# First attention of a two-layer decoder: values on column tiles, norms on ACT, adjacency summed in PSUM

## The chip, the cores and the metric

The kernel runs on one core of one Trainium2 chip. The metric is the device time of one execution in microseconds; the time before is the median of three runs, 707.44 us (707.2 to 707.47).

## The reference

Two decoder layers on x of 4 x 256 x 256. The change touches the first two additions of the first layer: attention with 16 heads of 16 columns and a bias by distance, and a "cross attention" that mixes the normalised x with a sparse adjacency made from a context. After them come an expert layer with a shared expert, and the second layer, which are left as they are.

```python
q, k, v = proj(Wq, bq), proj(Wk, bk), proj(Wv, bv)      # [B, 16, 256, 16]
scores = einsum('bhqd,bhkd->bhqk', q, k) / sqrt(16)
scores = where(causal, -inf, scores) + alibi
out = einsum('bhqk,bhkd->bhqd', softmax(scores), v)
attn = out.transpose(0, 2, 1, 3).reshape(B, S, E) @ Wo.T + bo

sim = ...                                # from the context alone, [B, 256, 256]
threshold = top_k(sim, 76)[..., -1:]
A = sigmoid(sim) * (sim >= threshold)
A = (A + swapaxes(A, -1, -2)) * 0.5
xattn = (1.0 - gamma) * norm(x) + gamma * A

x = x + attn
x = x + xattn
x = x + ffn(norm(x))                     # router, 8 experts, shared expert
```

## The kernel before

Each engine has its own list of instructions, and semaphores join them. After norms and the projections of q, k and v comes one loop over steps n = 0 to 63, and five more as a tail: b, h = divmod(n, 16) is the batch and the head. I call n mod 16 the place. The loop's order is written by hand. In step n, POOL multiplies q by a mask of the head's 16 rows into one of four buffers `qm` (L527); TensorE makes the scores (L1445, L1446) in one of three banks; VectorE adds the bias, finds the extreme of each row and writes `pr` (L825, L827); ACT makes the exponentials and their sums `psums` (L1177); TensorE, three steps later, turns the probabilities by three transposes (L1453), ACT evicts them to `prT`, and TensorE, five steps later, makes the values: three matmuls of 16 columns each with `prT` as the stationary operand (L1462 to L1466). The scores of a step wait for its `qm`, and for VectorE's work on the step three before.

VectorE finds the 76th largest value of each row of `sim` by MAX8 and MATCH_REPLACE8 (`topk_parts`, places 0 to 13, in the first batch from 4), then the threshold `mask` (place 14) and the product with 1 + tanh (`adj`, place 15).

What follows the last head of batch b is spread over later steps: a part with offset o stands in step 16(b + 1) + o (`batch_at`), so offsets 0 to 15 are places of the next batch and 16 and up of the one after it. `EPILOGUE` lists VectorE's parts; each stands ahead of its step's scores work. Before the change:

```python
EPILOGUE = ((7, "heads"), (10, "low"), (11, "adjacency"), (12, "residual"), (13, "statistics"), (15, "norm"),
            (16, "add norm"), (17, "add adjacency"), (18, "statistics"), (21, "third norm"))
...
for offset, stage in ((8, heads_transposed), (9, adjacency_transposed), (10, heads_out)):
```

"heads" takes the reciprocal `prec` of the sums (L767) and scales the values into `on`; `heads_transposed` turns `on`, ACT copies it rounded to `oh`, "low" makes the rest `ol`, and `heads_out` (L1358 to L1360) multiplies by the last attention weight in three products of split operands (`awh`, `awl`). `adjacency_transposed` turns `adj` (L1427), and VectorE adds `adj` to it (`adj_sum`). Then VectorE adds the projection to x, takes statistics (L677), POOL makes the reciprocal root `rstd` (`roots_of`), VectorE normalises, adds the normalised x times `gam`, adds the adjacency (L792), takes statistics again and normalises into `xn`, which TensorE turns for the expert layer.

After the loop the last batch's epilogue stands between the four parts of the shared expert (`shared_up`, `shared_gate`, `shared_hidden`), then the router's logits, `shared_down` (L1482), and the experts. SP's queue issues transfers in order: the expert weights `gu` (8 of 1 MB), `sd` (0.5 MB, the shared expert's second weight) and `dn`. `sim`, `qm` and the context lie in memory over the end of `gu`: its last three loads therefore wait for the last projection (`wo_ready`) and the last sum of the adjacency (`adj_summed`), L402, with `sd` behind them at L403.

Of the kernel before, what the change touches and what calls it, by code (L numbers as in the profile page):

```python
# [33 lines left out]
NSLOT = T + NEXP - 1  # L34
HALF = B * S // 2
# [26 lines left out]
def decoder(nc, a, sorted_in, sorted_out, out):  # L62
    ctx = ExitStack()
    with ctx:
# [12 lines left out]
        def sem(name):  # L77
# [21 lines left out]
        rstd = sb("rstd", [P, 2, TB])  # L99
        bcol = sb("bcol", [P, 4])  # L100
# [12 lines left out]
        at_gu_tail = cursor[0] - 3 * K * 2 * FI * 4  # L113
# [8 lines left out]
        v = sb("v", [P, T, E])  # L122
        awh = sb("awh", [P, 4, K, E], F32R)
        awl = sb("awl", [P, 4, K, E], F32R)
        alibi = sb("alibi", [P, H0, S])
        at_raw = cursor[0]
        aw = sb("aw", [P, 4, K, E])
        cursor[0] = at_raw
        on = sb("on", [P, TB, E])
        oh = sb("oh", [P, K, S], F32R)  # L130
        ol = sb("ol", [P, K, S], F32R)
        adj = sb("adj", [P, TB, S])
        pr = sb("pr", [P, PR, 3 * P])
        prT = sb("prT", [P, 2, 3 * P])
# [4 lines left out]
        adj_sum = sb("adj_sum", [P, TB, S])  # L139
        brow = sb("brow", [P, 2, E])  # L140
# [9 lines left out]
        qm = sb("qm", [P, QM, S])  # L150

# [134 lines left out]
        o_out, oT_ready, oh_ready, ol_ready, wo_ready = (sem(n) for n in ("o_out", "oT_ready", "oh_ready", "ol_ready", "wo_ready"))  # L286
        epi_step, topk_step, tanh_ready, adj_ready, adjT_ready, adj_summed, mask_step = (
            sem(n) for n in ("epi_step", "topk_step", "tanh_ready", "adj_ready", "adjT_ready", "adj_summed", "mask_step"))
# [60 lines left out]
        def norm_bank(n):  # L349
# [4 lines left out]
        EPILOGUE = ((7, "heads"), (10, "low"), (11, "adjacency"), (12, "residual"), (13, "statistics"), (15, "norm"),  # L354
                    (16, "add norm"), (17, "add adjacency"), (18, "statistics"), (21, "third norm"))
# [19 lines left out]
        def _(sp):  # L375
# [5 lines left out]
            for w in range(4):  # L381
                sp.dma_start(aw[:, w, :, :], a["aw"][w].rearrange("(k p) n -> p k n", p=P)).then_inc(aw_in[w], 16)
# [6 lines left out]
            for e in range(NEXP - 3):  # L389
                sp.dma_start(gu[:, e], a["gu"][e].rearrange("(k p) n -> p k n", p=P)).then_inc(gu_in, 16)  # L390
# [75 lines left out]
        def _(pool):  # L466
# [21 lines left out]

            def root(n, slot):
                pool.wait_ge(var_ready, n + 1)  # L490
                pool.tensor_tensor(rstd[:, slot], ve[:, slot], mhalf[:], ALU.pow).then_inc(rstd_ready, 1)
# [5 lines left out]
            for w in range(4):  # L497
# [19 lines left out]
            def roots_of(b, n):  # L517
                pool.wait_ge(var_ready, b * 2 + B + 1 + n)
                pool.tensor_tensor(rstd[:, 0], ve[:, 0], mhalf[:], ALU.pow).then_inc(rstd_ready, 1)

            for n in range(STEPS + TAIL):
                b, h = divmod(n, H0)
                if n < STEPS:
                    if h == 0:
# [3 lines left out]
                                       headmask[:, h % HB:h % HB + 1].broadcast_to([P, S]), ALU.mult)\  # L528
# [142 lines left out]
        def _(dve):  # L671
# [56 lines left out]
            for b in range(B):  # L728
                if b + 1 < B:
                    low_part(b + 1, b + 1)  # L730
                if b < B - 1:
                    topk_parts(TOPK_DONE[0] * b // (B - 1), TOPK_DONE[0] * (b + 1) // (B - 1))
                dve.wait_ge(v_ready, b + 1)
                dve.tensor_tensor(v[:, TB * b:TB * b + TB, :], ps[2][:].rearrange("p (t e) -> p t e", t=TB),
                                  brow[:, 0:1, :].broadcast_to([P, TB, E]), ALU.add).then_inc(v_out, 1)
# [10 lines left out]
            def reached_threshold(b):  # L746

                at = (TOPK - 1) % 8
                dve.wait_ge(topk_step, (b + 1) * TOPK_LINKS)
                for t in range(TB):  # L750
# [4 lines left out]
            def sparse_adjacency(b):  # L755

                dve.wait_ge(mask_step, b + 1)
                dve.wait_ge(tanh_ready, b + 1)
                dve.scalar_tensor_tensor(flat(adj[:]), flat(tanh_sim[:]), 1.0, flat(mask[:]), ALU.add, ALU.mult)\
                    .then_inc(adj_ready, 1)  # L760

            def epilogue(b, part, link):

                xb = x[:, ds(b * TB, TB), :]
                if part == "heads":
                    dve.wait_ge(p_ready, b * H0 + H0)
                    link(dve.reciprocal(prec[:], psums[:, b % 2]))  # L767
                    dve.wait_ge(pv_ready, b * H0 + H0)
                    dve.tensor_tensor(on[:].rearrange("p t (h d) -> p (t h) d", h=H0),
                                      ps[4 + b % 2][:].rearrange("p (a d) -> p a d", d=D0),  # L770
                                      flat(prec[:]).unsqueeze(2).broadcast_to([P, TB * H0, D0]),
                                      ALU.mult).then_inc(o_out, 1)
                elif part == "low":
                    dve.wait_ge(oh_ready, b + 1)
                    dve.tensor_tensor(flat(ol[:]), ps[7][:], flat(oh[:]).bitcast(F32), ALU.subtract).then_inc(ol_ready, 1)
                elif part == "adjacency":
                    dve.wait_ge(adjT_ready, b + 1)
                    dve.tensor_tensor(flat(adj_sum[:]), ps[4 + b % 2][:], flat(adj[:]), ALU.add)\
                        .then_inc(adj_summed, 1)
# [1108 lines left out]
```

## Time and profile before

| | |
|---|---|
| median of three runs | 707.44 us (707.2 to 707.47) |
| the profiled execution itself | 703.94 us |
| its span | 702.0 us, mean granted TensorE clock 0.991 |
| TensorE busy | 664.7 us, 95% |
| VectorE busy | 329.2 us, 47% |
| ACT busy | 282.4 us, 40% |
| POOL busy | 243.7 us, 35% |

The shares are means over the whole kernel, whose stages have different limits; the first attention is the stretch from about 36 to 160 us. PE is TensorE's matmuls, PEld its weight loads, DVE VectorE, ACT ScalarE, POOL GpSimd and SP the engine that issues most transfers; "idle before" a group is what its engine waited ahead of it, with what ended the wait. The granted clock is a share of 2.4 GHz. A line such as L825 is a line of the kernel before.

### The profile page before, as it was taken

How to read it: one execution, taken by the hardware profiler on the slowest of the kernel's cores; microseconds unless marked ns; L12 is line 12 of the kernel's file. 1: busy time of each engine (PE TensorE's matmuls, PEld its weight loads, DVE VectorE, ACT ScalarE, POOL GpSimd, SP SyncE). 2: the span in 40 equal slices, each digit the busy share in tenths (PEclk: the TensorE clock that was granted, in tenths of full speed). 3: DMA queues.
4: the chain of work that ended last, by engine and by line, in shares of the span. 5: the costliest groups of instructions: out<-in, count | busy, mean ns of one | idle time of the engine just before them, and what ended most of it. 6: DMA issues, size and time to landing. Idle time of an engine off the chain costs nothing.

```text
span 702.0 us, 11094 instructions
## 1 busy us (share of the span) xinstructions
PE 664.7 (95%) x3950; PEld 565.4 (81%) x3950; DVE 329.2 (47%) x956; ACT 282.4 (40%) x612; POOL 243.7 (35%) x240
## 2 busy tenths in 40 slices
PE   8989999998789999987999999999999999988997
PEld 6978979897555666676898889888888888888997
DVE  5989999985411111172111121212121212289898
ACT  6588677852412222154333333333333333620431
POOL 5067543510220000166457353443444412333311
PEclk9999999998999999999999999999999999999999
DMA  8450000003921111024101010101100004000001
GB/s 266 187 173 2 2 1 2 2 1 139 362 100 30 46 45 46 31 61 161 57 23 39 22 37 23 58 23 37 37 22 0 0 1 135 30 1 1 1 16 46
DMA packets 25050, 39.81 MB, mean 57 GB/s; under 512 B 3184, under 2 KB 17712, under 8 KB 24880
## 3 DMA queue, kind: packets, MB, share of 16 engines
q1 hardware_dynamic: 24240, 37.17, 16.0%
q0 software_dynamic: 768, 2.10, 0.9%
q8 instruction: 25, 0.41, 0.2%
q14 instruction: 17, 0.14, 0.1%
HBM read 33.23 MB, written 6.03 MB: 56 GB/s over the span
## 4 chain that ended last, share of the span: by engine, by line
PE 77%; DVE 12%; ACT 3%; POOL 3%; issue 3%; DMA 1%; DVEq 0%; POOLq 0%; ACTq 0%
PE banks L1358 12%; PE banks L1360 12%; PE banks L1359 12%; PE banks L1569 7%; PE banks L1674 4%; PE banks L1663 4%; PE banks L1585 4%; PE banks L1453 2%; PE banks L1446 2%; PE banks L1732 2%; PE banks L1675 2%; PE banks L1664 2%; PE banks L1445 2%; DVE xn L686 2%; PE banks L1466 1%
## 5 line engine op out<-in xcount | busy, mean ns | idle before, releaser
L950 DVE TENSOR_TENSOR masked<-banks,decay 128x768 f32<-128x768 f32 x32 | 30.6, 957 | 152.7 <-PE banks L1664 152.7
L604 POOL TENSOR_TENSOR square_sum<-square_sum,squares 128x512 f32<-128x512 f32 x32 | 41.1, 1285 | 130.1 <-ACT squares L1276 130.1
L1358 PE MATMUL banks<-xh,wh 128*128 128x512 f32 x192 | 78.1, 407 | 1.4 <-DVE xl L696 1.4
L1360 PE MATMUL banks<-xh,wl 128*128 128x512 f32 x192 | 75.1, 391 | 0.0
L1359 PE MATMUL banks<-xl,wh 128*128 128x512 f32 x192 | 75.0, 390 | 0.0
L527 POOL TENSOR_TENSOR qm<-qT,headmask 128x256 f32<-128x256 f32 x64 | 39.7, 624 | 51.0 <-PE banks L1446 50.9
L1569 PE MATMUL banks<-gu,xgT 128*128 x120 | 54.2, 594 | 1.8 <-ACT xgT L1210 1.8
L957 DVE SCALAR_TENSOR_TENSOR heads<-gd,banks 128x512 f32 (+1 forms) x32 | 22.0, 688 | 63.6 <-PE banks L1675 63.6
L1276 ACT ACTIVATE squares<-banks 128x512 f32<-128x512 f32 x32 | 19.1, 598 | 64.5 <-DVE heads L957 64.5
L1358 PEld LDWEIGHTS banks<-xh,wh 128*128 128x128 f32 x192 | 36.2, 188 | 7.9 <-DVE xl L696 1.7
L1360 PEld LDWEIGHTS banks<-xh,wl 128*128 128x128 f32 x192 | 36.0, 188 | 8.1
L1569 PEld LDWEIGHTS banks<-gu,xgT 128*128 128x128 f32 x120 | 22.6, 190 | 24.6 <-issue 24.0
L1359 PEld LDWEIGHTS banks<-xl,wh 128*128 128x128 f32 x192 | 36.2, 189 | 6.4
L1358 PE MATMUL banks<-vh,xh 128*128 128x256 f32 x128 | 37.7, 294 | 1.1 <-ACT vd L1270 1.1
L1446 PE MATMUL banks<-kT,qm 128*128 128x256 f32 x128 | 38.2, 380 | 0.0
L1674 PE MATMUL banks<-masked,vd 128*128 128x256 f32 x128 | 38.2, 380 | 0.0
L1663 PE MATMUL banks<-qd,kd 128*128 128x256 f32 x128 | 38.1, 379 | 0.0
L1177 ACT ACTIVATE pr<-pr,nmax 128x128 f32<-128x128 f32 x64 | 25.5, 399 | 29.2 <-DVE nmax L827 29.1
L899 DVE TENSOR_TENSOR rh<-banks,rgate 128x512 f32<-128x512 f32 x15 | 10.4, 691 | 57.2 <-PE banks L1578 36.8
L1359 PE MATMUL banks<-vl,xh 128*128 128x256 f32 x128 | 36.2, 283 | 0.0
L1360 PE MATMUL banks<-vh,xl 128*128 128x256 f32 x128 | 36.2, 282 | 0.0
L1453 PE MATMUL banks<-ident,pr 128*128 128x128 f32 x192 | 32.0, 276 | 3.8 <-ACT prT L1184 3.4
(276 smaller groups left out, 1834.1 us busy)
## 6 DMA issues: line engine op xcount, KB each, us to landing
gu<-in_gu SPq DMA_DIRECT2D x8, 1024.0 KB, 9.7
head_raw<-in_heads SPq DMA_DIRECT2D x16, 384.0 KB, 3.0
dn<-in_dn SPq DMA_DIRECT2D x8, 512.0 KB, 9.6
v_raw<-in_vpairs SPq DMA_DIRECT2D x8, 256.0 KB, 2.6
wo<-in_wo SPq DMA_DIRECT2D x1, 2048.0 KB, 7.7
sorted_in<-zero_row SPq DMA_DIRECT2D x15, 128.0 KB, 3.5
xg<-sorted_in SPq DMA_DIRECT2D x15, 128.0 KB, 2.2
sorted_out<-yb SPq DMA_DIRECT2D x15, 128.0 KB, 1.7
```

What stands on the lines that cost most here:

```text
L527: pool.tensor_tensor(qm[:, n % QM, :], qT[:, h // HB, ds(b * S, S)], headmask[:, h % HB:h % HB + 1].broadcast_to([P, S]), ALU.mult)\
L604: pool.tensor_tensor(square_sum[:, half], square_sum[:, half], squares[:, half], ALU.add)\
L950: dve.tensor_tensor(masked[:, p], banks[:, 4:6, 0:S + P], decay[:, ds(h, 1), :].broadcast_to([P, TB, S + P]), ALU.mult).then_inc(masked_re ...
L1358: pe.matmul(dst, lh, rh, start=first, stop=False)
L1359: pe.matmul(dst, lh, rl, start=False, stop=False)
L1360: return pe.matmul(dst, ll, rh, start=False, stop=last)
L1446: pe.matmul(bank[:, P:3 * P], qm[:, n % QM, P:2 * P], kT[:, h // HB, ds(b * S, S)], start=True, stop=True).then_inc(s_ready, 1)
L1453: last = pe.transpose(ps[2 + n % 2][:, i * P:(i + 1) * P], pr[:, n % PR, i * P:(i + 1) * P], ident[:])
L1569: last = pe.matmul(ps[1 + 4 * (j % 2) + bank][:], xgT[:, j % 2, k, :], gu[:, ds(e, 1), k, bank * FI:(bank + 1) * FI], start=(k == 0), stop ...
L1585: last = pe.matmul(ps[4][:, 0:E], rhT[:, j % 2, m, :], dn[:, ds(e, 1), m, :], start=(m == 0), stop=(m == FB - 1))
L1663: pe.matmul(ps[4 + j][:, 0:S], kd[:, i, c0:c0 + P], qd[:, i, c0:c0 + S], start=True, stop=True)
L1674: pe.matmul(ps[6 + p][:, j * S:(j + 1) * S], vd[:, t, i * D1:(i + 1) * D1], masked[:, p, j, 0:S], start=True, stop=False)
```

## The change

- The heads of a half of E are taken in the order `TURN`, and the values come four heads at a time (`values(g)`, after every fourth step): the values of even or odd heads, with zeros between them (`v_even`, `v_odd`, written in halves on VectorE), are the stationary operand in tiles of 32 columns, the probabilities stream, and the result stands turned, [E, S]. `prT` gets eight buffers.
- The sums can't be applied per row then. VectorE's reciprocal ("sums", offset 3), POOL's `spread_sums` over the 16 columns of each head (offset 4), TensorE's `sums_spread` (transposes, offset 8), ACT's copy `spread_out` (offset 9), and VectorE's "heads" (offset 10), a product with the values, take the place of "heads", `heads_transposed`, `oT_high` and "low".
- The output projection is four FP32 matmuls with the unsplit weight `awo`; the split of that weight on ACT and POOL goes.
- `adj` and its transpose are summed in PSUM by matmuls with the identity; "add adjacency" reads the bank. Threshold and product are one operation per tile; POOL adds 1 to the tanh (place 12).
- The two norms become ACT passes with scale and bias (`blend`, offset 15, and `third_norm`, offset 21); the scale holds 1 + `gam` times `rstd`, made by POOL in `roots_of`.
- Four `gu` loads instead of three wait, now for `adj_added`, as `qm`, `prT` and `v_odd` lie in their place.

```diff
+LATE = 4
+NG = 4
+TURN = (0, 2, 4, 6, 1, 3, 5, 7)
...
-        EPILOGUE = ((7, "heads"), (10, "low"), (11, "adjacency"), (12, "residual"), (13, "statistics"), (15, "norm"),
-                    (16, "add norm"), (17, "add adjacency"), (18, "statistics"), (21, "third norm"))
+        EPILOGUE = ((3, "sums"), (10, "heads"), (13, "residual"), (13, "statistics"), (17, "add adjacency"),
+                    (18, "statistics"))
...
             sp.wait_ge(wo_ready, B)
-            sp.wait_ge(adj_summed, B)
-            for e in range(NEXP - 3, NEXP):
+            sp.wait_ge(adj_added, B)
+            for e in range(NEXP - LATE, NEXP):
                 sp.dma_start(gu[:, e], a["gu"][e].rearrange("(k p) n -> p k n", p=P)).then_inc(gu_in, 16)
             sp.dma_start(sd[:], a["sd"].rearrange("(f p) n -> p f n", p=P)).then_inc(sd_in, 16)
...
             def roots_of(b, n):
                 pool.wait_ge(var_ready, b * 2 + B + 1 + n)
-                pool.tensor_tensor(rstd[:, 0], ve[:, 0], mhalf[:], ALU.pow).then_inc(rstd_ready, 1)
+                step(pool.tensor_tensor(rstd[:, 0], ve[:, 0], mhalf[:], ALU.pow))
+                if n == 0:
...
+                    step(pool.tensor_tensor(rstd[:, 0], rstd[:, 0], gam[:, 1:2].broadcast_to([P, TB]), ALU.mult))
+                    pool.tensor_tensor(coef[:, 0], rstd[:, 0], ones[:, 0:TB], ALU.add)
+                step(pool.tensor_tensor(coef[:, 1], mv[:, 0, :, 0], rstd[:, 0], ALU.mult))
+                pool.tensor_tensor(coef[:, 1], zero_row[:, 0:TB], coef[:, 1], ALU.subtract).then_inc(rstd_ready, 1)
+
+            def spread_sums(b):
...
+                pool.wait_ge(sums_ready, 2 * b + 1)
+                pool.tensor_tensor(on[:].rearrange("p t (h d) -> p (t h) d", d=D0),
+                                   flat(prec[:]).unsqueeze(2).broadcast_to([P, TB * H0, D0]),
+                                   ones[:, 0:1].unsqueeze(2).broadcast_to([P, TB * H0, D0]), ALU.mult).then_inc(sums_ready, 1)
 
             for n in range(STEPS + TAIL):
                 b, h = divmod(n, H0)
+                if batch_at(n, 4) is not None:
+                    spread_sums(batch_at(n, 4))
+                if h == 12 and n < STEPS:
+                    pool.wait_ge(tanh_ready, b + 1)
+                    pool.tensor_scalar(tanh_sim[:], tanh_sim[:], 1.0, None, ALU.add).then_inc(sig_ready, 1)
...
                 for t in range(TB):
-                    last = dve.tensor_scalar(mask[:, t, :], sim[:, ds(b * TB + t, 1), :], top8[:, b * TB + t, at:at + 1], None,
-                                             ALU.is_ge)
-                last.then_inc(mask_step, 1)
...
+                    last = dve.scalar_tensor_tensor(adj[:, t, :], sim[:, b * TB + t, :], top8[:, b * TB + t, at:at + 1],
+                                                    tanh_sim[:, t, :], ALU.is_ge, ALU.mult)
+                last.then_inc(adj_ready, 1)
...
+                if part == "sums":
                     dve.wait_ge(p_ready, b * H0 + H0)
...
+                    dve.reciprocal(prec[:], psums[:, b % 2]).then_inc(sums_ready, 1)
+                elif part == "heads":
...
+                    dve.tensor_tensor(flat(oT[:]), ps[4 + b % 2][:], flat(oT[:]), ALU.mult).then_inc(o_out, 1)
...
+                    dve.scalar_tensor_tensor(xb, ps[4 + b % 2][:].rearrange("p (t e) -> p t e", t=TB), gam[:, 3:4], xb,
+                                             ALU.mult, ALU.add).then_inc(adj_added, 1)
...
+            def blend(b):
...
+                act.wait_ge(rstd_ready, b * 2 + B + 1)
+                for t in range(TB):
+                    last = act.activation(x[:, b * TB + t, :], x[:, b * TB + t, :], ACT.Identity, scale=coef[:, 0, t:t + 1],
+                                          bias=coef[:, 1, t:t + 1])
+                last.then_inc(blended, 1)
...
             shared_gate(0)
-            oT_high(B - 1)
             high_part(2 * B - 2, B - 2)
-            for i in range(1, FB):
-                shared_gate(i)
+            blend(B - 1)
+            shared_gate(1)
+            third_norm(B - 1)
+            shared_gate(2)
+            shared_gate(3)
...
                 for i in range(TB):
+                    pe.matmul(bank[:, i * S:(i + 1) * S], ident[:], adj[:, i, :], start=True, stop=False)
                     for j in range(TB):
...
+                        last = pe.matmul(bank[:, (i * TB + j) * P:(i * TB + j + 1) * P], adj[:, j, i * P:(i + 1) * P], ident[:],
+                                         start=False, stop=(j == TB - 1))
...
+            def values(g):
+
+                b, k, odd = g // 4, g // 2 % 2, g % 2
+                pe.wait_ge(pT_out, NG * (g + 1))
...
+                vb, bank = (v_even, v_odd)[odd], ps[4 + b % 2]
+                for q0, t, part in ((0, 0, slice(0, 2 * P)), (P, 1, slice(2 * P, 3 * P))):
+                    for u in range(NG):
+                        c0 = k * P + u * 2 * D0
+                        last = pe.matmul(bank[u * 2 * D0:(u + 1) * 2 * D0, k * S + q0:(k + 1) * S],
+                                         vb[:, b * TB + t, c0:c0 + 2 * D0], prT[:, (NG * g + u) % (2 * NG), part],
+                                         start=(t == 0 and not odd), stop=(t == 1 and odd == 1))
+                last.then_inc(pv_ready, 1)
...
-                if 5 <= n < STEPS + 5:
-                    values(n - 5)
+                if 5 <= n < STEPS + 5 and (n - 5) % NG == NG - 1:
+                    values((n - 5) // NG)
...
-                for offset, stage in ((8, heads_transposed), (9, adjacency_transposed), (10, heads_out)):
+                for offset, stage in ((8, sums_spread), (11, heads_out), (11, adjacency_transposed)):
...
-            heads_transposed(B - 1)
+            sums_spread(B - 1)
+            heads_out(B - 1)
             adjacency_transposed(B - 1)
             pe.wait_ge(sh_ready, 1)
             transpose_norm(2 * B - 2, B - 2)
-            heads_out(B - 1)
             shared_up(1)
```

## Rows read from the trace of the kernel before

**Rows 1.** VectorE's groups by form, 36:160 us: count, busy, ns, idle.

```profile
L825 DVE CUSTOM_DVE_ANT_0 pr<-banks,alibi 128x128 f32<-128x128 f32 x64 | 18.2, 284 | 7.4 <-PE banks L1446 6.1 <-DVE gam L744 0.6
```

**Rows 2.** VectorE's timeline: start us, us, engine, line, operation, tiles, count.

```profile
55.32 0.27 DVE L825 CUSTOM_DVE_ANT_0 pr<-banks,alibi 128x128 f32<-128x128 f32 x1
...
73.90 0.34 DVE L767 RECIPROCAL prec<-psums 128x32 f32<-128x32 f32 x1
...
84.36 0.29 DVE L825 CUSTOM_DVE_ANT_0 pr<-banks,alibi 128x128 f32<-128x128 f32 x1
...
97.58 0.28 DVE L825 CUSTOM_DVE_ANT_0 pr<-banks,alibi 128x128 f32<-128x128 f32 x1
...
98.80 0.27 DVE L825 CUSTOM_DVE_ANT_0 pr<-banks,alibi 128x128 f32<-128x128 f32 x1
...
100.13 0.28 DVE L825 CUSTOM_DVE_ANT_0 pr<-banks,alibi 128x128 f32<-128x128 f32 x1
...
116.31 0.29 DVE L825 CUSTOM_DVE_ANT_0 pr<-banks,alibi 128x128 f32<-128x128 f32 x1
...
117.66 0.74 DVE L677 BATCH_NORM_STATS2 stats<-x 128x6 f32<-128x256 f32 x2
...
118.84 0.29 DVE L825 CUSTOM_DVE_ANT_0 pr<-banks,alibi 128x128 f32<-128x128 f32 x1
...
119.40 0.75 DVE L708 MAX8 top<-work 128x8 f32<-128x256 f32 x2
...
122.76 0.69 DVE L759 SCALAR_TENSOR_TENSOR adj<-tanh_sim,mask 128x512 f32<-128x512 f32 x1
...
146.92 0.29 DVE L825 CUSTOM_DVE_ANT_0 pr<-banks,alibi 128x128 f32<-128x128 f32 x1
```

**Rows 3.** TensorE's timeline, place 10 of the second batch.

```profile
78.00 0.63 PE L1427 MATMUL banks<-ident,adj 128*128 128x128 f32 x4
...
78.47 0.39 PE L1445 MATMUL banks<-kT,qm 128*128 128x128 f32 x2
...
79.13 0.49 PE L1453 MATMUL banks<-ident,pr 128*128 128x128 f32 x3
...
79.46 0.29 PE L1462 MATMUL banks<-v,prT 128*128 128x16 f32 x2
...
80.05 0.36 PE L1358 MATMUL banks<-awh,oh 128*128 128x256 f32 x1
```

**Rows 4.** TensorE's weight loads, a 64-row matmul between 128-row ones.

```profile
594.72 0.29 PEld L1754 LDWEIGHTS banks<-ex,ctx 64*128 64x128 f32 x2 [0.33 <-issue]
```

**Rows 5.** Groups by line, POOL, 36 to 160 us.

```profile
L510 POOL TENSOR_TENSOR suh<-shared_raw,ones 128x512 fp32r<-128x512 f32 x2 | 2.1, 1040 | 0.0
...
L527 POOL TENSOR_TENSOR qm<-qT,headmask 128x256 f32<-128x256 f32 x64 | 39.7, 624 | 51.0 <-PE banks L1446 50.9
```

**Rows 6.** ACT's timeline, passes with a scale per row.

```profile
183.15 3.30 ACT L1202 ACTIVATE xn<-xn,score 128x256 f32<-128x256 f32 x8
```

**Rows 7.** SP's queue, its transfer's landing, VectorE's timeline, 167 to 174 us.

```profile
167.87 1.41 SPq L402 DMA_DIRECT2D gu<-in_gu  x3
...
169.32 0.55 SPq L403 DMA_DIRECT2D sd<-in_sd  x1
...
sd<-in_sd SPq DMA_DIRECT2D x1, 512.0 KB, 11.1
...
172.89 0.74 DVE L792 SCALAR_TENSOR_TENSOR x<-adj_sum,gam,x 128x512 f32<-128x512 f32 x1
```

**Rows 8.** TensorE's timeline; windows: PE, PEld, DVE, ACT, POOL busy, clock, DMA, GB/s.

```profile
178.00:179.00 1.00, 0.00 (x0) 0.00 (x0) 0.38 (x1) 0.98 (x3) 0.00 (x0) 1.00 1.10 354
...
184.51 8.81 PE L1482 MATMUL banks<-sd,hT 128*128 128x256 f32 x32
...
185.00:186.00 1.00, 1.00 (x3) 0.75 (x3) 0.86 (x4) 1.00 (x4) 0.00 (x0) 0.50 1.10 349
...
299.83 7.14 PE L1482 MATMUL banks<-sd,hT 128*128 128x256 f32 x32 [1.46 <-issue]
```

More of the change, by code:

```diff
@@ L486, in _ @@
                 .then_inc(span_ready, 1)
+            for half, dst in ((1, v_even), (0, v_odd)):
+                pool.memset(dst[:].rearrange("p t (i s d) -> p (t i) s d", s=2, d=D0)[:, :, half, :], 0.0).then_inc(consts, 1)
             def root(n, slot):
@@ L496, in _ @@
             root(3, 1)
-            for w in range(4):
+            for w in range(3):
                 pool.wait_ge(awh_ready, w + 1)
@@ L762, in epilogue @@
+                last.then_inc(adj_ready, 1)
             def epilogue(b, part, link):
                 xb = x[:, ds(b * TB, TB), :]
-                if part == "heads":
+                if part == "sums":
                     dve.wait_ge(p_ready, b * H0 + H0)
[L767 to L779, printed above, removed]
+                    dve.reciprocal(prec[:], psums[:, b % 2]).then_inc(sums_ready, 1)
+                elif part == "heads":
+                    dve.wait_ge(sums_turned, b + 1)
+                    dve.wait_ge(pv_ready, (b + 1) * H0 // NG)
+                    dve.wait_ge(o_out, 2 * b + 1)
+                    dve.tensor_tensor(flat(oT[:]), ps[4 + b % 2][:], flat(oT[:]), ALU.mult).then_inc(o_out, 1)
@@ L834, in _ @@
                 elif h == H0 - 2:
-                    reached_threshold(b)
-                else:
                     sparse_adjacency(b)
             epilogue(B - 1, "heads", link)
-            epilogue(B - 2, "third norm", link)
-            epilogue(B - 1, "low", link)
             shared_hidden(0)
             low_part(2 * B - 2, B - 2)
-            for part in ("adjacency", "residual", "statistics", "norm", "add norm"):
+            for part in ("residual", "statistics"):
                 epilogue(B - 1, part, link)
@@ L850, in _ @@
             shared_hidden(2)
-            epilogue(B - 1, "third norm", link)
             shared_hidden(3)
@@ L1164, in shared_gate, with spread_out, third_norm @@
                 act.activation(gate[:, i % 2, :], ps[shared_banks(i)[0]][:], ACT.Silu).then_inc(sgate_ready, 1)
+            def blend(b):
[4 more added lines that the diff above has]
+                last.then_inc(blended, 1)
+            def spread_out(b):
+                act.wait_ge(sums_turned, b + 1)
+                act.activation(flat(oT[:]), ps[7][:], ACT.Copy).then_inc(o_out, 1)
+            def third_norm(b):
+                act.wait_ge(rstd_ready, b * 2 + B + 2)
+                for t in range(TB):
+                    last = act.activation(xn[:, b * TB + t, :], x[:, b * TB + t, :], ACT.Identity, scale=rstd[:, 0, t:t + 1],
+                                          bias=coef[:, 1, t:t + 1])
+                last.then_inc(xn_ready, TB)
             for n in range(STEPS + TAIL):
@@ L1472, in _ @@
             pe.wait_ge(sim_out, B)
+            pe.wait_ge(consts, 3)
             def shared_down(half):
```

129 lines of the change are left out of this document (61 added, 68 removed).

## The prediction, made before the result was known

> **What bounds the kernel now.** I read the profile in this order: the groups by line inside the first attention (36 to 160 us), then VectorE's and TensorE's timelines there, then the queue of transfers and TensorE's windows from 160 to 205 us. Of the 124 us of the loop over 64 heads, VectorE's first score operation waited 7.4 us in all, 6.1 of it for TensorE [rows 1]: VectorE is the engine that is nearly never free. TensorE is close behind: a step is 0.66 for the scores, 0.33 for turning the probabilities and 0.59 for the values, 1.6 us [rows 3], so 16 steps and their epilogue of about 3 us make 29 us, where a batch takes 30.6 to 32. After the loop TensorE goes on nearly without a break to the end, so a delay there goes to the end one to one.
>
> I measure the loop by the start of a batch's head 12 (steps 12, 28, 44, 60): 55.32, 84.36, 116.31 and 146.92 [rows 2], three rounds of 29.04, 31.95 and 30.61 us.
>
> **The change, part by part.**
>
> *VectorE.* Per batch it loses the low part, the sum of the adjacency, "add norm" and the two normalisations, and the threshold with its product becomes one pass of 0.7. At 0.69 for a pass over 512 columns [rows 2] that is about 4 us of a batch. Taken alone it would be worth 12 us. It is not, because of what now stands between the engines.
>
> *Values.* Four heads go in eight matmuls instead of twelve. 384 score columns take 0.66 [rows 3], so 256 columns cost 0.44 and 128 cost 0.22, each in two equal passes. The trace shows no two matmuls at once, so I bound the group: one after the other it is 4 x (0.44 + 0.22) = 2.64 us; all four tiles at once, 0.66. I take that a tile's second pass runs beside the next tile's first, since TensorE starts matmuls in order and the two passes of one matmul stand next to each other: five passes of 0.22 and four of 0.11, 1.54 us. To that comes the change of tile shape. Where a 64-row matmul stands between 128-row ones, the weight loads sat idle 0.33 us ahead of it [rows 4]; I add that once per group: 1.87 (bounds 0.99 and 2.97), beside 4 x 0.59 = 2.36 now.
>
> On that idle the Trainium skill (TensorEngine Tiling (Array Packing), Key Properties) says that a change of tiling mode drains TensorE, and the 0.33 agrees with it. The same section lets different tiles run loads and matmuls in parallel, and the page TensorE: Matmul & The Clock Gate (Measured speedup vs the span model) has 2.38 times for three column tiles; no run so far shows it, and by it a group would lie near the low bound.
>
> *TensorE's epilogue.* The output projection becomes four FP32 matmuls, 4 x 0.44 = 1.76. The adjacency becomes two of 256 and four of 128 columns, another 1.76, where four transposes took 0.47 [rows 3]. Both stand at place 11 (place = step modulo 16).
>
> *The ring.* Place 3 on VectorE makes the reciprocal (0.34). POOL's spread stands at place 4 ahead of that step's qm and waits for it. Queued behind it on POOL is qm, TensorE's scores wait for qm, and everything of TensorE waits behind the scores. POOL normally runs up to four steps ahead, and now it stands there until VectorE arrives. So one round is a chain with no slack:
> - VectorE from head 12 to the reciprocal: five steps with top-k, of 1.22 or 1.33, mean 1.28; two bare ones of 0.56; three passes of 0.7 (residual, the fused threshold, add adjacency), two statistics of 1.18 [rows 2], and the 0.34. Five are places 12, 13, 0, 1, 2: 6.40 + 1.12 + 2.1 + 2.36 + 0.34 = 12.32.
> - POOL: a pass over 512 with a broadcast operand, 1.04, and qm, 0.62 [rows 5], with handovers 1.9.
> - TensorE from the scores of place 4 to those of place 12: 9 x 0.66 + 8 x 0.33 + two times four transposes 0.94 + 1.76 + 1.76 = 13.04, and two groups of values, 3.74. Handing over, 0.2.
>
> Sum 31.2. The second round has slightly more top-k, 31.4 against 31.95: -0.55. The third has less, 30.9 against 30.61: +0.3. The first has no epilogue of a batch before it (3.76 less on VectorE, 0.47 less on TensorE, 1.2 more top-k): 28.2 against 29.04, -0.85. Together -1.1 us: VectorE's 4 us per batch become waits, at place 4 for POOL and at places 4 to 12 for TensorE.
>
> *Ahead of head 12.* The fourth weight split leaves POOL and no epilogue is under way; of the 6.1 us waited for TensorE [rows 1] a part falls here: gain 0 to 2, I take 1.0.
>
> *ACT and POOL else.* Blend and third norm are four passes of 256 columns, 3.30/8 = 0.41 each [rows 6], 1.6 us per batch; ACT waits for rstd with the next exponential behind it, but VectorE's and TensorE's waits of the ring cover that. If the cover went, it would be 1.6 per batch. The tanh's "+ 1" on POOL (at most 1.04 by [rows 5]) waits at place 12 for the tanh of place 8; four steps cover it. The memsets ahead of the first root run while POOL waits for x. The values' eviction in two halves costs VectorE about 0.1 per batch, inside the 1.0 above.
>
> *After the loop: the late weights.* SP used to go on at 167.87, when the last output projection was done. Now it waits for the last add adjacency, which stood at 172.89 and took 0.74 [rows 7]: 173.63. What the shorter path to the projection gains ahead of it, I give back to POOL's four further small operations, ACT's pass and the gate queued between. Behind SP's wait stand four gu instead of three, then sd. sd was issued at 169.32 and took 11.1: landed at 180.4; TensorE wanted it at 184.51 [rows 7, 8], so 4.1 us of slack. Now it comes 5.8 later by the wait, and one more MB at 349 GB/s [rows 8] is 3.0: 189.2. TensorE starts the shared down projection 4.7 us later (bounds 2 and 8: by 3 us either way on the wait). Up to 4.1 us of its own delay in the tail hide under that.
>
> *The clock.* At place 3 TensorE stands idle some 4.5 us in each round (its scores of place 3 need only VectorE's place 0, the next need POOL). Rows go both ways: an idle stretch at 178 to 179 kept the clock, and the sparse stretch before 184 was followed by 0.50 at 185 [rows 8], that is 1.2 instead of 2.4 GHz. The price is in one line: the same 32 matmuls took 8.81 us there and 7.14 later [rows 8], 1.67. Three falls would be 5.0, none 0; with rows for both I take half, 2.5.
>
> Sum: -1.0 - 1.1 + 4.7 + 2.5 = +5.1 us. The profiled execution itself took 703.94 us; against it that is 709.0. The median of the timed runs is 707.44, so I forecast 712.5.
>
> **The rivals.**
> - *All four column tiles at once.* For it: different tiles write different partitions. Against: the two passes of one tile stand between. A group is 0.88 cheaper, six times in the rounds and once in the tail: -6.2, so 706.3. This is the mechanism of the two pages named above.
> - *No overlap at all.* A group is 1.1 dearer, seven times: +7.7, so 720.2. For it: no row shows an overlap.
> - *VectorE's relief comes through (faster).* If qm of place 4 is there when TensorE wants it, the ring is open, and a round is VectorE's own work: 12.32 + 8 x 1.28 + 2 x 0.7 = 24.0, and some 2 us idle as now, 26 instead of 31 to 32; the first about 24. That is -16, no clock fall; with -1.0 and the tail's +4.7, 695. It decides from the point where POOL gets the reciprocal 2 us before TensorE reaches place 4. Against it: VectorE carries add adjacency and statistics at places 1 and 2, just ahead of the reciprocal.
> - *The tail hides the late weights.* If the last add adjacency comes as early as the projection did, only the added MB stays, and 4.1 of slack hides it: 707.8, no change.
>
> **How the numbers follow.** What a measurement of this kernel can tell from no change is 0.2%, 1.4 us. Forecast 0.46 (its own range 708.9 to 717: clock 0 to 5, tail 2 to 8), all tiles at once 0.16, no overlap 0.20, relief through 0.13, tail hidden 0.05. Faster: the relief, half of the first rival and a little of the forecast's low end (both tail and clock cheap), 0.27; same: the rest of the first and the last rival, 0.11; slower 0.62. The range goes from 700 (between relief and the first rival) to 721 (no overlap).
>
> **What would show it.** In the profile after: POOL's spread at each place 4 waiting for the reciprocal, and TensorE idle for 4 us or more ahead of the scores of place 4; VectorE's waits for TensorE's scores grown from 6.1 to 20 us or more; head 12 of the four batches 28, 31 and 31 us apart. A group of values takes 1.5 to 1.9 us from its first matmul to the next scores, with column tiles in its form. The gu transfers are issued about 173, and TensorE's first sd matmul waits for a transfer. Wrong would be: VectorE still without waits in the loop (then the relief came through), sd landed before TensorE comes to it, or values at 1 us or 3 us.

## The result, and the profile after

The changed kernel takes 720.01 us (median of four runs, 719.04 to 721.1) against 707.32 for the kernel before beside it: ratio 1.0187, interval 1.0168 to 1.0205. It is 12.7 us slower. The direction was forecast, and the time lies in the stated range, close to its upper end; but the forecast was 5.1 us, 7.6 too few.

Where the time went is read by cutting both spans (702.0 and 718.8 us) at VectorE's heads 12, at its last head and at TensorE's first matmul with an expert's weights:

| stretch | before | after | difference | forecast |
|---|---|---|---|---|
| start to head 12 | 55.32 | 55.04 | -0.3 | -1.0 |
| first round | 29.04 | 31.49 | +2.5 | -0.85 |
| second round | 31.95 | 33.69 | +1.7 | -0.55 |
| third round | 30.61 | 32.96 | +2.4 | +0.3 |
| price of the clock, all rounds | | in the rounds above | | +2.5 |
| last head 12 to last head 15 | 5.59 | 5.82 | +0.2 | 0 |
| last head to the first expert matmul | 51.4 | 57.9 | +6.4 | +4.7 |
| from there to the end | 498.1 | 501.9 | +3.8 | 0 |

The last stretch holds the same program in both. In this profile of the changed kernel the clock fell once in it, at 658.9 us; in that of before it did not, nor in another execution of the changed kernel (below), where the stretch took 499.5. The profiled execution of before was itself 3.4 under its median. So of the 12.7 us, 6.5 lie in the loop and 6.4 in the tail. The -0.3 ahead of head 12 says little: in seven other profiles of kernels with nearly the same start it came at 54.6 to 55.8 us, and in one (e3, below) at 62.3.

VectorE's group over the loop, which answers to [rows 1]: the idle time ahead of its first score operation rose from 7.4 to 22.9 us, 21.1 of it for TensorE.

```profile
L839 DVE CUSTOM_DVE_ANT_0 pr<-banks,alibi 128x128 f32<-128x128 f32 x64 | 18.0, 282 | 22.9 <-PE banks L1483 21.1 <-DVE x L807 0.9 <-DVE gam L775 0.7
```

The three rounds of the changed kernel as windows (us; then PE, PEld, DVE, ACT, POOL busy with counts; granted clock, DMA share, GB/s). VectorE was busy 26.2, 30.3 and 28.5 us in the rounds of before; here it has 10.4 us less to do in all, and each round is longer:

```profile
55.04:86.53 31.49, 26.22 (x195) 19.49 (x185) 23.37 (x120) 22.99 (x85) 21.83 (x28) 0.95 0.01 2
86.53:120.22 33.69, 27.27 (x206) 20.06 (x205) 26.31 (x125) 24.54 (x87) 15.77 (x28) 0.95 0.00 1
120.22:153.18 32.96, 27.27 (x206) 20.51 (x205) 24.98 (x117) 24.44 (x87) 15.93 (x28) 0.95 0.01 1
```

The waits of the loop (who waits for whom: us in total, times, longest). POOL's spread waits for the reciprocal, TensorE's scores for POOL, VectorE for TensorE:

```profile
POOL on L539 <- DVE prec L792: 23.2, 3, 8.8
DVE pr L839 <- PE banks L1483: 21.1, 14, 2.7
PE banks L1490 <- ACT prT L1214: 12.5, 13, 1.5
PE banks L1482 <- POOL qm L554: 8.3, 4, 2.9
```

VectorE's timeline, answering to the heads 12 and the reciprocal of [rows 2]: in the second round the reciprocal ends 13.82 us after head 12 begins, and the next head 12 comes 19.87 us after that. The last line is the last add adjacency.

```profile
86.53 0.29 DVE L839 CUSTOM_DVE_ANT_0 pr<-banks,alibi 128x128 f32<-128x128 f32 x1 [2.70 <-PE banks L1483]
...
100.02 0.33 DVE L792 RECIPROCAL prec<-psums 128x32 f32<-128x32 f32 x1
...
120.22 0.29 DVE L839 CUSTOM_DVE_ANT_0 pr<-banks,alibi 128x128 f32<-128x128 f32 x1 [2.71 <-PE banks L1483]
...
181.44 0.74 DVE L807 SCALAR_TENSOR_TENSOR x<-banks,gam,x 128x512 f32<-128x512 f32 x1
```

POOL behind that reciprocal: the spread, then four qm, two additions of the bias to x and the root of the second statistics, without a gap to 106.35.

```profile
100.43 1.04 POOL L539 TENSOR_TENSOR on<-prec,ones 128x512 f32<-128x512 f32 x1 [7.66 <-DVE prec L792]
101.42 1.19 POOL L554 TENSOR_TENSOR qm<-qT,headmask 128x256 f32<-128x256 f32 x2
102.57 0.73 POOL L561 TENSOR_TENSOR x<-x,brow 128x256 f32<-128x256 f32 x1
103.25 1.19 POOL L554 TENSOR_TENSOR qm<-qT,headmask 128x256 f32<-128x256 f32 x2
104.39 0.73 POOL L561 TENSOR_TENSOR x<-x,brow 128x256 f32<-128x256 f32 x1
105.09 0.71 POOL L528 TENSOR_TENSOR rstd<-ve,mhalf 128x2 f32<-128x2 f32 x1
...
106.15 0.20 POOL L534 TENSOR_TENSOR coef<-zero_row,coef 128x2 f32<-128x2 f32 x1
```

TensorE's timeline, answering to [rows 3] and [rows 8]. A group of values is 0.78 us from its first matmul to the next scores (71.06 to 71.84). At place 4 TensorE is idle 2.87 us for qm. At place 11 the projection and the adjacency hold it from 115.88 to 119.36. After the loop its first matmul with sd waits 2.46 us for the transfer.

```profile
71.06 0.86 PE L1504 MATMUL banks<-prT,v_odd 128*32 128x256 f32 x16
71.84 0.49 PE L1482 MATMUL banks<-kT,qm 128*128 128x128 f32 x2
...
102.09 0.49 PE L1482 MATMUL banks<-kT,qm 128*128 128x128 f32 x2 [2.87 <-POOL qm L554]
...
103.98 1.51 PE L1504 MATMUL banks<-prT,v_odd 128*32 128x256 f32 x16
105.42 0.70 PE L1482 MATMUL banks<-kT,qm 128*128 128x128 f32 x2
...
115.88 1.89 PE L1473 MATMUL banks<-awo,oT 128*128 128x256 f32 x8
117.61 0.59 PE L1462 MATMUL banks<-adj,ident 128*128 128x256 f32 x2
...
119.36 0.39 PE L1482 MATMUL banks<-kT,qm 128*128 128x128 f32 x2
...
196.36 9.68 PE L1523 MATMUL banks<-sd,hT 128*128 128x256 f32 x32 [2.46 <-DMA sd<-in_sd]
```

The granted clock in two windows of one microsecond, the idle stretch of place 3 to 4 and the work behind it (columns as above): the clock fell to 0.50 in each round, at 61.5, 102.5 and 136.6 us, for 3.4 us each time.

```profile
99.00:100.00 1.00, 0.22 (x3) 0.00 (x0) 1.00 (x6) 0.53 (x3) 0.00 (x0) 1.00 0.00 0
...
103.00:104.00 1.00, 1.00 (x8) 0.47 (x7) 0.55 (x3) 0.00 (x0) 1.00 (x3) 0.50 0.00 0
```

SP's queue, answering to [rows 7]; it goes on when the add adjacency of 181.44 (above) has ended:

```profile
182.27 2.15 SPq L408 DMA_DIRECT2D gu<-in_gu  x4
184.46 0.53 SPq L409 DMA_DIRECT2D sd<-in_sd  x1
```

### The profile page after: what moved, and what is told of

It reads as the page before. It is cut to its first block, busy times and chain, and to the rows that moved or that the text cites. A ratio compares the mean times of both kernels' runs of the same rounds, so it can differ in the third digit from the quotient of the medians.

```text
span 718.8 us, 10897 instructions
## 1 busy us (share of the span) xinstructions
PE 656.0 (91%) x3838; PEld 534.9 (74%) x3838; DVE 314.6 (44%) x928; ACT 289.2 (40%) x627; POOL 256.3 (36%) x273
## 4 chain that ended last, share of the span: by engine, by line
PE 64%; DVE 14%; issue 9%; POOL 5%; ACT 4%; DMA 3%; SPq 1%; POOLq 0%; ACTq 0%; DVEq 0%
PE banks L1392 10%; PE banks L1394 10%; PE banks L1393 10%; PE banks L1610 6%; PE banks L1715 4%; PE banks L1704 4%; PE banks L1626 4%; PE banks L1523 2%; PE banks L1773 2%; DVE xn L713 2%; PE banks L1716 2%; PE banks L1705 2%; DMA sd<-in_sd 2%; POOL qm L554 1%; DVE work L738 1%
## 5 line engine op out<-in xcount | busy, mean ns | idle before, releaser
L1490 PEld LDWEIGHTS banks<-ident,pr 128*128 128x128 f32 x192 | 23.2, 145 | 28.2 <-ACT pr L1207 23.3
L1482 PE MATMUL banks<-kT,qm 128*128 128x128 f32 x128 | 27.7, 300 | 9.3 <-POOL qm L554 8.3
```

The lines of the kernel that those rows point to most:

```text
L1490: last = pe.transpose(ps[2 + n % 2][:, i * P:(i + 1) * P], pr[:, n % PR, i * P:(i + 1) * P], ident[:])
```

## The experiments

The kernels were timed in three sets, each beside the kernel before: 707.04 us in the first set (e1 to e4), 706.15 in the second (the changed kernel again, e5 to e7), 706.86 in the third (e8, e9). Ratios are to that. A ratio is not the quotient of the two medians, and differs from it by up to 0.5% (e4: 1.0148 against 1.0192); so a difference of 2 to 3 us between two kernels is read from the traces, not from the times. The rounds are those of each kernel's own profile.

**The spread three steps later (e1).**

```diff
-                if batch_at(n, 4) is not None:
-                    spread_sums(batch_at(n, 4))
+                for o in (4, 7):
+                    sb_ = batch_at(n, o)
+                    if sb_ is not None and (sb_ == B - 1) == (o == 4):
+                        spread_sums(sb_)
```

> POOL's spread of the sums stands three steps later (place 7 instead of place 4; for the last batch unchanged). Theory (the ring): POOL waits behind VectorE's reciprocal at place 4 and TensorE behind POOL; three steps later the reciprocal is long done, POOL's wait of 28 us in all falls under 5, TensorE's waits for qm (8.3 us) go, the rounds from head 12 to head 12 fall from 31.5, 33.7 and 33.0 to about 28 each, and the kernel gains about 12 us, to 708. Rival (TensorE and ACT set the round anyway): the wait only moves to the turning of the spread at place 8, and the kernel gains less than 2 us.

713.76 us, ratio 1.0085 (1.005 to 1.012). The rounds fell to 27.97, 32.79 and 30.55, and the last head 15 came at 151.9 instead of 159.0, 7.1 us earlier. TensorE's waits for qm are gone from the list; VectorE's for TensorE fell to 12.3:

```profile
DVE pr L841 <- PE banks L1485: 12.3, 12, 2.7
...
POOL on L539 <- DVE prec L794: 9.5, 3, 4.8
```

So the ring is real and the rival of this run falls, but opening it gives 7 us and not 12. Of POOL's 9.5, 4.8 is the last batch's spread, which this run leaves at place 4; in the rounds it waits 4.7 (2.4 in two of them), and no score waits for qm behind that. What comes next is the block of place 11 (VectorE's longest wait is still 2.7) and ACT's copies. In the second round of this execution the clock fell at 90.0.

**The late loads released by TensorE's last adjacency (e2).**

```diff
-            sp.wait_ge(adj_added, B)
+            sp.wait_ge(adjT_ready, B)
```

> SP's late loads wait for the last adjacency on TensorE (173.8 us in the trace of the change) instead of the last add adjacency on VectorE (182.2). Theory (late weights): sd lands about 8 us earlier, at 188, TensorE's shared down projection no longer waits 2.4 us for it, and the kernel gains 2 to 3 us. Rival (the tail's own chain of norms is what is late): the loads come earlier, but TensorE reaches the shared down projection no sooner and the gain is under 1 us.

717.75 us, ratio 1.0117 (1.0069 to 1.0166). The loads are issued 14.8 us after the last head 15 instead of 23.3. TensorE no longer waits for sd, the 32 matmuls take 7.13 instead of 9.68 because the clock does not fall there, and the first expert matmul comes 53.4 us after the last head instead of 57.9:

```profile
172.97 2.44 SPq L408 DMA_DIRECT2D gu<-in_gu  x4
```

```profile
192.83 7.13 PE L1523 MATMUL banks<-sd,hT 128*128 128x256 f32 x32
```

The tail is therefore 4.5 of its 6.4 us shorter in this trace: 2.46 by the wait, some 2 by the clock. But the fall was moved and not removed: here the clock fell at 211.3, as the first expert matmul began (211.56), and again at 655.1 and 696.0, and the stretch from there to the end took 504.1 instead of 501.9. The whole kernel gained 2.3 by the medians, about what the wait is worth. The loop is the same program as in the changed kernel, and here its first round had no fall of the clock: it took 29.91 instead of 31.49.

**The adjacency at place 13 (e3).**

```diff
-                for offset, stage in ((8, sums_spread), (11, heads_out), (11, adjacency_transposed)):
+                for offset, stage in ((8, sums_spread), (11, heads_out), (13, adjacency_transposed)):
```

> The adjacency's matmuls stand at place 13 instead of 11, so that TensorE's two blocks of 1.7 us no longer stand together. Theory (places 4 to 12 of the ring are TensorE's): VectorE's step 12 comes 1.7 us earlier in each of three rounds, and at place 13, where VectorE has the residual and the statistics, the block is hidden: gain 3 to 5 us. Rival (it is only moved): head 12 comes earlier but place 13 or 14 later by the same, gain under 1 us.

716.06 us, ratio 1.0107 (1.0073 to 1.0142), 4 us under the changed kernel, as the theory has it. VectorE's step 12 came 2.25 us after step 11 instead of 4.01, and from there to step 15 it took 6.95 in place of 6.84. The rounds are 28.16, 31.92 and 31.36, without a fall of the clock in the loop; against rounds without a fall (29.91 in e2, 33.68 and 32.92 in e4, below) that is 1.6 to 1.8 less in each. This execution is not like the others of its kernel: it took 719.41, since TensorE's matmuls ran at half their rate until 26 us (0.21 us apart, then 0.11) and head 12 came 7 us late, and its granted clock of 0.992 behind that is the highest of the eleven.

**TensorE kept at work ahead of the falls (e4).** The added matmuls write a PSUM bank that nobody reads.

```diff
+                for _w in range(1 if 9 <= n <= 16 else 4 if n in (19, 35, 51) else 0):
+                    pe.matmul(ps[7][:, 0:S], ident[:], kT[:, 0, 0:S], start=True, stop=True)
```

> TensorE makes matmuls that nobody reads where it was sparse before each fall of its clock: one of 256 columns in each of the steps 9 to 16, and four at place 3 of each later batch. Theory (the falls are on the path): the three falls in the loop to 0.50 go, and with them 1.7 us each: gain about 4 to 5 us. Rival (the falls lie in waits, or come elsewhere): the falls go or move, and the time stays within 1.5 us.

720.61 us, ratio 1.0148 (1.0096 to 1.0199). The three falls are gone, and the rounds are 30.34, 33.68 and 32.92: 1.15 us less in the first, nothing in the other two. So the clock, priced at 2.5 for the three rounds, costs 1.1, or 1.6 by e2, whose first round had no fall and no added matmuls (29.91). In the second and third another wait stands where the half clock stood. TensorE goes through places 4 and 5 at full speed and then stands 1.27 us ahead of turning the third norm, at place 6. The profile names no releaser there; the third norm itself, on ACT, waited 1.28 us for POOL's root and ended at 106.20 (second excerpt):

```profile
104.54 0.49 PE L1490 MATMUL banks<-ident,pr 128*128 128x128 f32 x3
106.30 0.63 PE L1402 MATMUL banks<-ident,xn 128*128 128x128 f32 x4 [1.27 <-issue]
```

```profile
105.11 1.09 ACT L1185 ACTIVATE xn<-x,coef,rstd 128x256 f32<-128x256 f32 x2 [1.28 <-POOL coef L534]
```

After the loop the clock fell four times between 158 and 203 us, and the tail was 2.3 us longer than the changed kernel's, where it fell at 160.5 and 194.6. By the time the rival holds: no gain.

**The changed kernel again.**

> The changed kernel once more, unaltered, on the chip of this call, as the measure for the other three. Every theory: 719 to 721 us, about 12.7 above the kernel before.

718.5 us, ratio 1.0177 (1.0158 to 1.0196); 31.29, 33.69 and 32.94 us for the rounds, though the third had no fall of the clock this time.

**Another order within a group of values (e5).**

```diff
-                for q0, t, part in ((0, 0, slice(0, 2 * P)), (P, 1, slice(2 * P, 3 * P))):
-                    for u in range(NG):
+                for u in range(NG):
+                    for q0, t, part in ((0, 0, slice(0, 2 * P)), (P, 1, slice(2 * P, 3 * P))):
```

> The same eight matmuls of a group of values in another order: both of one column tile in succession, then the next tile, instead of the first of all four tiles and then the second of all four. Theory (different tiles run at once wherever they stand in the order): a group stays at 0.8 to 0.9 us and the time stays within 1 us of the changed kernel. Rival (matmuls start in order, as the prediction took it, so that only the seam between two tiles overlaps): a group grows to 1.5 us or more, and with two groups in TensorE's part of each round the kernel is 2 to 5 us slower.

720.74 us, ratio 1.0209 (1.0191 to 1.0227). The group takes 0.81 us (86.23 to 87.04), and the first expert matmul comes at 216.4 us as in the changed kernel of the same set. The 2.2 us by which the medians differ lie behind that (502.6 against 499.5), in a stretch that both share, with falls of the clock at 658 and 699 us that the other execution did not have. The theory holds for the group; whether the falls behind it have to do with the change is open.

```profile
86.23 0.88 PE L1504 MATMUL banks<-prT,v_odd 128*32 128x256 f32 x16
87.04 0.49 PE L1482 MATMUL banks<-kT,qm 128*128 128x128 f32 x2
```

**The two norms back on VectorE (e6).** ACT's steps of `blend` and `third_norm` go, and the same scale and bias become tensor_scalar operations in VectorE's epilogue, at the same offsets (the third norm likewise):

```diff
+                elif part == "blend":
...
+                        last = dve.tensor_scalar(x[:, ds(b * TB + t, 1), :], x[:, ds(b * TB + t, 1), :], coef[:, 0, t:t + 1],
+                                                 coef[:, 1, t:t + 1], ALU.mult, ALU.add)
...
-                if batch_at(n, 15) is not None:
-                    blend(batch_at(n, 15))
-                if batch_at(n, 21) is not None:
-                    third_norm(batch_at(n, 21))
```

> The two norms go back from ACT to VectorE (same scale and bias, same places). Theory (VectorE's relief lies in waits, and ACT's passes hold the exponentials behind POOL's root): VectorE's busy time grows by some 1.5 us per batch, its waits for TensorE shrink by about as much, and the kernel stays within 2 us of the changed one. Rival (the moved norms are worth their time on VectorE): 1.5 us per batch slower, 5 to 6 us in all.

723.4 us, ratio 1.0234 (1.0203 to 1.0265), 4.9 over the changed kernel of its set. The second and third round grew by 1.3 and 1.2 us; the first, in which no norm stands, took 29.91 without a fall of the clock, as in e2. VectorE's waits for TensorE shrank from 21.1 to 17.0, and it took over ACT's wait for POOL's root (2.6 us). So in the rounds that hold the norms the rival is right: as long as the ring is closed, VectorE's part of it is on the path. The 4.9 us are not shown to come from there. The tail was 2.7 us shorter, and the first expert matmul came 0.6 us earlier than in the changed kernel of the set, here first:

```profile
216.44 1.12 PE L1610 MATMUL banks<-gu,xgT 128*128 x2 [0.57 <-ACT xgT L1244]
```

```profile
215.85 2.10 PE L1618 MATMUL banks<-gu,xgT 128*128 x3 [0.57 <-ACT xgT L1252]
```

What is longer lies behind that, in the program that both share: 505.5 against 499.5 us, with four falls of the clock (216.7, 336.2, 660.4 and 701.4) where the other had none. Executions of equal mean clock lie close: 718.2 us here and 718.5 there at 0.986, 720.9 and 720.1 at 0.983. Whether moving the norms brings these falls is open.

**Four moves together (e7).** e1, e2, e3, and after the loop:

```diff
+            shared_gate(1)
             blend(B - 1)
-            shared_gate(1)
+            shared_gate(2)
             third_norm(B - 1)
-            shared_gate(2)
```

> Four moves together: POOL's spread at place 7, the adjacency at place 13, the late loads waiting for the last adjacency on TensorE, and after the loop the second gate of the shared expert ahead of the last blend on ACT. Theory (each lies in another stretch, so they add): 7 + 4 + 2.3 from the single runs and 1 to 2 for the gate, some 15 us under the changed kernel, 705, a little under the kernel before. Rival (they free the same slack): gains do not add, 710 or more, above the kernel before.

702.56 us, ratio 0.9955 (0.9937 to 0.9972): 15.9 under the changed kernel of its set, and 0.5% under the kernel before. The gains add, as far as times tell; the gate was not moved alone. The rounds are 26.21, 29.54 and 28.99 with the clock at 1.00 throughout, 13.2 us less in all than in the changed kernel of the set, some 1.4 of it by the fall in that kernel's first round; VectorE's waits for TensorE in the loop are down to 7.7:

```profile
DVE pr L841 <- PE banks L1485: 7.7, 13, 1.0
```

**The bias additions later, with the clock kept up (e8).** e4 and:

```diff
-                    if h in (5, 7):
-                        t = TB * b + (h - 5) // 2
+                    if h in (9, 11):
+                        t = TB * b + (h - 9) // 2
```

> The kernel with the unread matmuls that keep the clock up, and in it POOL's two additions of the projection's bias to x (0.73 us each) moved from places 5 and 7 to places 9 and 11. Theory (after it has stood at place 4, POOL's own queue sets TensorE until place 6, through the reciprocal root behind these additions, ACT's third norm and the turning of it): TensorE's idle 1.3 us ahead of that turning goes, rounds two and three fall from 33.7 and 32.9 to about 32.4 and 31.6, the first from 30.3 to 29.5 or so. Rival (TensorE's own work and ACT's copies set that part): the rounds stay within 0.4 us.

716.1 us, ratio 1.015 (1.0121 to 1.018). The second and third round are 32.29 and 31.55, as the theory said to 0.1 us; the first kept its 30.34, where 29.5 was expected: no root stands behind the spread there, as the second statistics of the first batch come only in the second round. The time is not under e4's as a ratio (1.015 against 1.0148), so the reading rests on the rounds. The turning of the third norm follows without an idle time:

```profile
104.59 0.49 PE L1490 MATMUL banks<-ident,pr 128*128 128x128 f32 x3
104.97 0.63 PE L1402 MATMUL banks<-ident,xn 128*128 128x128 f32 x4
```

**The same as a fifth move on the four (e9).**

> The kernel of the four moves with the bias additions at places 9 and 11 as a fifth. There the spread stands at place 7 and POOL is ahead, with the root behind an addition at place 7 and ACT's third norm waiting 0.4 us for it. Theory (POOL's queue): 0.4 to 1 us per round in two rounds, 1 to 2 us under the kernel of the four moves, so about 701. Rival: POOL has slack there, no change within 1 us, 702 to 703.

701.65 us, ratio 0.9937 (0.9912 to 0.9962). The rounds are 26.21, 29.02 and 28.48, half a microsecond less in two of them. The interval of the ratio overlaps that of the four moves, so the time alone does not show the fifth. This version has the lowest median of all versions run, 0.6% under the kernel before.

## Why the prediction was wrong

**The ring: the mechanism was right, its sum was too small.** POOL's spread waited for the reciprocal, TensorE for POOL, and VectorE's relief became waits, 21.1 us of them, as forecast. But the rounds were 3.3, 2.3 and 2.1 us longer than the sums, and that although the values were cheaper than in the sum. Of the 7.6 us missing in the forecast, some 5 lie here, 1.7 in the tail and 0.7 ahead of head 12. Taken apart by the second round:

- *VectorE from head 12 to the reciprocal*, 12.32 in the sum, took 13.82. The mean of 1.28 for a step with top-k hid that place 13 has two parts of the search (2.01 us); the fused threshold is two operations, one per tile, 1.0 us in all instead of 0.7; and VectorE waited 0.4 for its own add adjacency. In the first round, 9.76 in the sum, it took 13.09, which is the whole miss of that round: places 12 and 13 hold two parts each, and place 1 waits 2.61 us for TensorE, a wait that the sum did not have. In e2, with no fall of the clock in that round, the wait is 1.04 and the way takes 11.52.
- *POOL, 1.9.* This is the step that failed in the second and third round: the text named qm as what is queued behind the spread, and went over to TensorE with one qm. Up to the scores of place 4 that was right (1.74 from the end of the reciprocal). But POOL had its whole queue behind it. The root of the second statistics stands behind four qm and two bias additions, ACT's third norm stands behind the root with the exponentials behind it, and TensorE turns that norm at place 6. With the clock at 1.00 (e4) the way from the reciprocal to that turning takes 7.2 us (99.09 to 106.30); by the terms of the sum, with a group of values at its measured 0.79, it is 5.7: 1.9, three scores, three turnings of 0.33 and the group. ACT's passes had been costed at nothing, with the ring's waits as their cover; there was no cover, because they lay in the ring. e8 shows it: 1.46 us less for POOL ahead of that root gave 1.39 and 1.37 us per round, and the way to the turning took 5.84 (99.13 to 104.97), nearly the 5.7 of the terms. The tanh's "+ 1", put at 1.04 at most, took 1.50, but four steps covered it as argued: no wait of TensorE for qm was found behind it.
- *TensorE to head 12.* The block of place 11 was in the sum with 3.52 and measured 3.48. Not in it were 0.89 us ahead of it, in which TensorE waits for ACT's copy of the probabilities, behind the tanh and the copy of the spread. Another 0.6 us or so of this way, in steps of 0.1 to 0.2, was not traced to a cause.
- *The values*, 1.87 a group, cost 0.79 at full clock, two groups a round: 2.2 us a round the other way, and less than the lower bound of 0.99. The sum took it that TensorE starts matmuls in order, so that only a seam between tiles overlaps; e5 shows otherwise. The first rival had the mechanism, and its price (0.99) was near. Its time of 706.3 was not, since it rested on the other terms of the same sum.

**The signs.** POOL's spread waited for the reciprocal at each place 4, VectorE's waits passed 20 us, and TensorE waited for sd. But TensorE stood idle 1.95, 2.87 and 2.88 us ahead of the scores of place 4, not 4 or more, and a group of values took 0.79, under the 1 us that was named as a sign of being wrong.

**The clock** fell in all three rounds of this profile, where half was taken; its price was 1.1 us (e4) to 1.6 (e2) and not 2.5. One fall came in the first round's sparse stretch ahead of place 3, not at the idle place named. Behind the stall of place 4, TensorE at half speed cost nothing while POOL's backlog set place 6: two delays beside each other cost the longer one.

**Ahead of head 12** a gain of 1.0 was taken; 0.3 came, within the scatter of that stretch.

**The tail: right in kind, 1.7 too small.** SP waited for the add adjacency, sd was issued 25.5 us after the last head (before: 16.8), landed in 11.9, and TensorE waited for it. TensorE's start on sd moved by 5.4 us against 4.7: the add adjacency came 2.0 us later than before, counted from the last head, since, by the order in the trace, POOL's four small operations, ACT's pass and the gate behind that pass were not given back by the earlier projection; no run takes these apart. Without the wait for sd (e2) TensorE still came to it 2.7 us later than before, by its own chain. The other 0.9 is the half clock during the 32 matmuls (9.68 against 8.81).

**The rivals.** The forecast's own range, 708.9 to 717, is narrower than its bounds added up (707.3 to 718.3); the result lies above both. Half of 0.16 and 0.05 make 0.13 for "same", where 0.11 was written. "No overlap at all" would give the measured time to 0.2 us, and its mechanism did not occur: a group took 0.79, not 2.97. A time that fits is no evidence for its cause; the row for the group decides. The relief "from the point where POOL gets the reciprocal in time" was put to the test by e1: 7.1 us and not 16, for places 11 and 12 hold the rest. e7, which moves the adjacency of place 11 too, is 6.9 us ahead of the kernel before at the last head 15 (145.6 against 152.5), 13.4 ahead of the changed one.

On the tiles, the Trainium skill (TensorEngine Tiling (Array Packing), Key Properties) says that different tiles load and multiply in parallel. The trace agrees: the four first matmuls of a group start within 0.02 us (71.057 to 71.077), and 2.64 us of work one after the other takes 0.78, 3.4 times less. The same section's drain at a change of mode is not seen as a gap here: scores follow 0.78 us after the first matmul of the group, so whatever it costs is within that.

## What to carry to other kernels

When an engine that works ahead gets an instruction with a late operand, price its whole queue behind that place, up to the last result that any other engine wants from it in the next steps, and not the next instruction alone. Put such an instruction as late in that queue as its user allows: three places were worth 7 us here. A relief on one engine in a chain through four shows up as waits unless the chain is shortened where it closes, and independent places of that chain did add up when all were mended.

## What the runs showed of the hardware

Matmuls of four column tiles started 7 ns apart. In e5, where both matmuls of a tile are issued in succession, the starts on record were again the first ones of all four tiles, 13 ns apart (86.235 to 86.275), and then the second ones: the group took 0.81 us against 0.78. The order of issue between tiles cost 0.03 us.

With less for TensorE to do, its clock fell where it had not before: in the profiles, the loop of before ran at 1.00, the changed one was at 0.50 (1.2 GHz) once in each round. Two of these falls came behind the idle time at place 4 (2.87 us in the second round); the first came in places 13 to 15, where VectorE set the step and TensorE waited a little between its matmuls at each. The falls are not bound to these places: with the same idle time of 2.9 us in the third round, the second profile of the changed kernel, e2 and e3 had no fall there. With the four moves, whose longest wait of VectorE for TensorE in the loop is 1.0 us, the rounds ran at 1.00 again.

Behind the first expert matmul all versions run the same program, and the time of that stretch goes with the number of falls of the clock in it while TensorE still has work: 498.1 and 499.5 us with none, 501.3 to 501.9 with one, 502.3 to 502.6 with two, 503.9 and 504.1 with three, 505.5 with four. That is 1.5 us for a fall on average (499.5 to 505.5 over four), as much as some of the changes compared above, so here two kernels are compared by the stretches that differ.
